# Value products over four query blocks, W_o and layer norm inside the last head, one tile for both remainders

### What does this kernel compute?

```python
x = x + mamba(layernorm(x))      # 512 channels, 16 states
x = x + ffn(layernorm(x))
x = x + attention(layernorm(x))  # 16 heads of 128, causal, b=1, t=1024
x = x + ffn(layernorm(x))        # the same weights again

def attention(x):
    ...
    logits = einsum('bhtd,bhds->bhts', q, k) * scale
    weights = softmax(logits + mask)
    out = einsum('bhts,bhsd->bhtd', weights, v)
    return out.reshape(b, t, h * dh) @ Wo + bo

def ffn(x):                      # weights are lut[idx], 256 -> 688 -> 256
    h = silu(x @ gate.T) * (x @ up.T)
    return h @ down.T
```

### What does the change do?

A slab of the value products now covers four query blocks instead of two in the first fifteen heads, with the second K unit and the first W_o unit at other steps. The last head keeps slabs of two. In it, W_o units and layer norm of finished tokens run as units; the rest of them run between the first tiles of gate and up. The 48 remaining columns of gate and of up lie in one stationary tile, at 0 and at 64, so that one product makes both. The second feed-forward's weights are loaded during the last head.

```diff
+        late_units = {4: [("O", NP - 1, 0)], 5: [("O", NP - 1, 1)], 6: [("N", 0)], 7: [("O", NP - 1, 2), ("N", 1)]}
+        last_units = {0: ("N", 2), 1: ("O", NP - 1, 3), 3: ("N", 3)}
+        WIDE = 2 * (NH - 1)
+        def slab(n):
+            h, i = divmod(n, NT)
+            if h < NH - 1:
+                return 2 * h + i // 4, i // 4 * 4, 4
+            return WIDE + i // 2, i // 2 * 2, 2
+
+        def slab_done(n):
+            return n >= 0 and (n % 4 == 3 if n < NT * (NH - 1) else n % 2 == 1)
...
         def step_units(n):
...
-            if i in (0, 2) and h + 1 < NH:
-                units.append(("K", h + 1, i // 2))
-            for t in {1: (0,), 3: (1,), 5: (2,), 7: (3,)}.get(i, ()):
+            if i in (0, 1) and h + 1 < NH:
+                units.append(("K", h + 1, i))
+            for t in {2: (0,), 3: (1,), 5: (2,), 7: (3,)}.get(i, ()):
                 if st < NT and r >= 1:
                     units.append(("O", r - 1, t))
                 if st >= NT and r + 1 < NP:
                     units.append(("V", r + 1, t))
+            if h == NH - 1:
+                units += late_units.get(i, [])
...
         def load_ffn_weights(e, f):
             for i in range(2):
-                if f == 1 and i == 1:
-                    e.wait_ge(pv_made, NH * NT // 2)
+                if f == 1 and i == 0:
+                    e.wait_ge(pv_made, WIDE)
...
         def gate_up(e, f, k, sides=(0, 1)):
...
             for g in sides:
-                mm = product(e, psum[0:MW[m], f_slot(k) + g], [
-                    (cut(wgu, slice(None), kt, slice(g * INTER + m * P, g * INTER + m * P + MW[m])),
+                at, rows = (g * FULL + m * P, P) if m < FM - 1 else (2 * FULL, UP_AT + FREM)
+                if g and m == FM - 1:
+                    continue
+                mm = product(e, psum[0:rows, f_slot(k) + g], [
+                    (cut(wgu, slice(None), kt, slice(at, at + rows)),
...
         def pe_ffn(e, f):
...
                     gate_up(e, f, k)
+                if f == 1 and k in last_units:
+                    pe_unit(e, last_units[k])
...
             def values(n):
                 h, i = divmod(n, NT)
-                s = n // 2
+                s, first, count = slab(n)
...
-                product(e, acc, [(vh(j), cut(pT_pair, slice(None), j, slice(None))) for j in range(i)], last=False)
-                mm = product(e, acc[:, P:SLAB], [(vh(i), cut(pT_pair, slice(None), i, slice(P, SLAB)))], first=False)
+                product(e, acc, [(vh(j), cut(pT_pair, slice(None), j, slice(0, count * P)))
+                                 for j in range(first + 1)], last=False)
+                for d in range(1, count):
+                    mm = product(e, acc[:, d * P:count * P],
+                                 [(vh(first + d), cut(pT_pair, slice(None), first + d, slice(d * P, count * P)))],
+                                 first=False, last=d == count - 1)
...
-                if n % 2 == 0 and n:
+                if slab_done(n - 1):
                     values(n - 1)
             values(NH * NT - 1)
-            for t, u in enumerate(last_units):
-                unit(u)
-                if t >= 2:
-                    turn_normed(e, 3, t - 2)
-            turn_normed(e, 3, 2)
-            turn_normed(e, 3, 3)
...
         def dve_ffn(e, f):
...
+                if f == 1 and k in last_units:
+                    dve_unit(e, last_units[k])
+                if f == 1 and k == 1:
+                    last_statistics(e, 3)
+                if f == 1 and k == 2:
+                    ln_normalise(e, 3, 3)
...
         def dve_attention(e):
...
+                p = n - (NH - 1) * NT
+                if p in (4, 5, 7):
+                    last_statistics(e, (4, 5, 7).index(p))
+                if p in (5, 6):
+                    ln_normalise(e, 3, p - 5)
             value_lo(NH * NT - 1)
-            dve_layer_norm(e, 3, lambda i: (unit_done, unit_no[("O", NP - 1, i // 2)] + 1),
-                           lambda i: None if i % 2 else unit(("O", NP - 1, i // 2)))
+            ln_normalise(e, 3, 2)
```

More of the change, by code:

```diff
@@ L28 @@
 INTERMEDIATE = 688
+GATE_UP = 1392
 EPS = 1e-5
@@ L73, in hybrid_block @@
     assert R == P and NT == 8 and KD == 2 and CT == 4 and NB == 2 and NS == 16 and NLUT == 16
+    UP_AT, FULL = P // 2, (FM - 1) * P
+    assert GATE_UP == 2 * FULL + UP_AT + FREM and FREM <= UP_AT
     MW = [min(P, INTER - m * P) for m in range(FM)]
@@ L137, in hybrid_block @@
         bp = cursor(building, rings_at)
-        BW = INTER // 2
+        BW = GATE_UP // 4
         KG, RG = 4, 32
@@ L198, in decay_at @@
             return psum[:, 4 + j] if j < CT else decay[j % 3]
-        late = (top - 4 * (KD * 2 * INTER + FM * DM) * 2 - 64) // 32 * 32
+        late = (top - 4 * (KD * GATE_UP + FM * DM) * 2 - 64) // 32 * 32
         assert late >= shared
@@ L206, in hybrid_block @@
         fw = cursor(late)
-        wgu = fw.pair("wgu", [P, KD, 2 * INTER])
+        wgu = fw.pair("wgu", [P, KD, GATE_UP])
         wdn = fw.pair("wdn", [P, FM, DM])
@@ L232, in hybrid_block @@
         q = [ap_.pair(f"q{i}", [P, TOK]) for i in range(2)]
-        pT = [ap_.pair("pT0", [P, NT, SLAB])]
+        wide_at = ap_.at
+        pT_wide = [ap_.pair("pT0", [P, NT // 2, BANK])]
+        pT_last = cursor(wide_at).pair("pT_last", [P, NT, SLAB])
         qstage0 = cursor(first, ap_.at).tile("qstage0", [P, HH, NH, HTOK])
@@ L238, in hybrid_block @@
         qstage = [qstage0, cursor(late).tile("qstage1", [P, HH, NH, HTOK])]
-        pT.append(cursor(top - 2 * 4 * NT * SLAB).pair("pT1", [P, NT, SLAB]))
+        pT_wide.append(cursor(top - 2 * 4 * NT * BANK).pair("pT1", [P, NT, BANK]))
         q_raw = [xn[:, i * NT // 2:(i + 1) * NT // 2].rearrange("p t c -> p (t c)").rearrange(
             "p (c t) -> p c t", c=NH) for i in range(2)]
-        wgu_dram = [nc.dram_tensor(f"wgu_dram{i}", [P, KD, 2 * INTER], F32, kind="Internal").ap() for i in range(2)]
+        wgu_dram = [nc.dram_tensor(f"wgu_dram{i}", [P, KD, GATE_UP], F32, kind="Internal").ap() for i in range(2)]
         wdn_dram = [nc.dram_tensor(f"wdn_dram{i}", [P, FM, DM], F32, kind="Internal").ap() for i in range(2)]
@@ L330, in hybrid_block @@
         for kt in range(KD):
-            for g in range(2):
-                for c in range(0, INTER, BW):
-                    builds.append((wgu_dram, (slice(None), kt, slice(g * INTER + c, g * INTER + c + BW)), P, BW))
+            for c in range(0, GATE_UP, BW):
+                builds.append((wgu_dram, (slice(None), kt, slice(c, c + BW)), P, BW))
         for m in range(FM):
@@ L359, in all_spilled, with turned_home @@
                 e.wait_ge(spilled[i], 32 * ((NBUILD + 2 - i) // 3))
+        late_units = {4: [("O", NP - 1, 0)], 5: [("O", NP - 1, 1)], 6: [("N", 0)], 7: [("O", NP - 1, 2), ("N", 1)]}
[8 more added lines that the diff above has]
+            return n >= 0 and (n % 4 == 3 if n < NT * (NH - 1) else n % 2 == 1)
+        SLABS = WIDE + NT // 2
+        def turned_home(s):
+            return pT_wide[s % 2] if s < WIDE else (pT_last, v2[0])[s % 2]
         def step_units(n):
@@ L378, in hybrid_block @@
         first_units += [("K", 0, s) for s in range(NB)] + [("V", 0, t) for t in range(NT // 2)]
-        last_units = [("O", NP - 1, t) for t in range(NT // 2)]
         all_units = list(first_units)
@@ L384, in hybrid_block @@
             all_units += units_at[n]
-        all_units += last_units
+        all_units += last_units.values()
         unit_no = {u: k for k, u in enumerate(all_units)}
-        hi_no = {u: k for k, u in enumerate(u for u in all_units if u[0] in "KV")}
+        hi_no = {u: k for k, u in enumerate(u for u in all_units if u[0] in "KVN")}
         wq_chunk = lambda u: u[1] * 4 + u[2] // 4
@@ L394, in hybrid_block @@
             loop_jobs += units_at[n]
-            if n % 2 == 0 and n:
-                loop_jobs.append(n // 2 - 1)
-        loop_jobs.append(NH * NT // 2 - 1)
+            if slab_done(n - 1):
+                loop_jobs.append(slab(n - 1)[0])
+        loop_jobs.append(SLABS - 1)
+        loop_jobs += last_units.values()
         job_no = {job: m for m, job in enumerate(loop_jobs)}
@@ L415, in unit_bank @@
                 return k % 6
-            if k < len(first_units):
-                return 4 + k % 4
-            return last_units.index(u)
+            return 4 + k % 4
         def wait_unit_bank(e, k):
@@ L620, in turn_normed, with turn_tokens @@
                 e.wait_ge(ln_lo, 4 * L + g - 1)
+            turn_tokens(e, psum[:, 6 + g % 2], g).then_inc(ln_turned, 1)
+        def turn_tokens(e, acc, g):
             for t in range(2):
                 for k in range(KD):
-                    mm = e.transpose(psum[:, 6 + g % 2, (2 * t + k) * P:(2 * t + k + 1) * P],
+                    mm = e.transpose(acc[:, (2 * t + k) * P:(2 * t + k + 1) * P],
                                      xn[:, 2 * g + t, k * P:(k + 1) * P], ident[:])
-            mm.then_inc(ln_turned, 1)
```

(200 more changed lines are left out.)

### Where does the old version spend its time?

One profiled execution on the slowest core, in us unless ns is written; L12 is line 12 of the kernel. 1 busy time (PEld: TensorE's weight loads), 2 busy tenths in 40 slices (PEclk: granted clock), 3 DMA queues, 4 the chain that ended last, 5 costly groups with the idle time before them and its releaser, 6 DMA issues.

```text
span 892.6 us, 16339 instructions
## 1 busy us (share of the span) xinstructions
PE 819.5 (92%) x6056; PEld 708.8 (79%) x6056; DVE 656.9 (74%) x1115; ACT 522.6 (59%) x993; POOL 463.8 (52%) x516
## 2 busy tenths in 40 slices
PE   5779779889789899997999999999999999997898
PEld 3557568668777678886989999999999989997677
DVE  6998999999997756557666667666667666675654
ACT  6567999999993221135655556555565655654222
POOL 4330689989993702516555465554555555532100
PEclk9999999999999999999999999999999999999999
DMA  7435541211110300581011110011111011201100
GB/s 246 160 123 160 183 155 48 66 49 48 48 36 1 118 24 25 185 322 30 19 37 48 36 49 29 8 49 36 49 36 37 13 36 48 76 1 63 65 24 25
DMA packets 29742, 62.77 MB, mean 70 GB/s; under 512 B 2688, under 2 KB 15776, under 8 KB 29152
## 3 DMA queue, kind: packets, MB, share of 16 engines
q1 hardware_dynamic: 29664, 61.72, 21.0%
HBM read 47.92 MB, written 13.80 MB: 69 GB/s over the span
## 4 chain that ended last, share of the span: by engine, by line
PE 61%; POOL 8%; DVE 6%; ACT 5%; issue 5%; POOLq 0%; ACTq 0%; DVEq 0%
PE psum L313 18%; PE psum L314 17%; PE psum L315 17%; POOL weighted L1977 7%; PE psum L994 6%; ACT decay L1215 2%; DVE neg_max L1749 1%; PE psum L981 1%; ACT probs L1337 1%; DVE oT_lo L1769 1%; ACT oT_hi L1354 1%; ACT scaledT L1234 1%; DVE hid_lo L1715 1%; DVE stats L1420 0%; DVE f_tanh L1667 0%
## 5 line engine op out<-in xcount | busy, mean ns | idle before, releaser
L1882 POOL TENSOR_SCALAR probs<-probs,row_inv 128x128 f32<-128x128 f32 (+7 forms) x128 | 96.4, 753 | 182.6 <-DVE row_inv L1755 182.5
L1977 POOL TENSOR_TENSOR weighted<-states,rows 128x512 f32<-128x512 f32 x128 | 155.2, 1248 | 7.6 <-DVE states L1608 5.7
L1348 ACT ACTIVATE pT_hi<-psum 128x512 fp32r<-128x512 f32 (+1 forms) x192 | 87.3, 490 | 100.7 <-PE psum L994 100.7
L1337 ACT ACTIVATE probs<-psum,neg_max 128x128 f32<-128x128 f32 (+7 forms) x128 | 95.1, 743 | 24.1 <-DVE neg_max L1749 19.9
L1763 DVE TENSOR_TENSOR pT_lo<-psum,pT_hi 128x512 fp32r<-128x512 f32 (+1 forms) x192 | 100.6, 552 | 11.3 <-ACT pT_hi L1348 10.1
L1749 DVE TENSOR_REDUCE neg_max<-psum 128x1 f32<-128x128 f32 (+7 forms) x128 | 95.6, 747 | 7.8 <-PE psum L981 7.3
L732 PE MATMUL psum<-ident,scaledT 128*128 128x128 f32 x496 | 80.4, 286 | 19.9 <-DVE states L1608 13.1
L1215 ACT ACTIVATE decay<-dt,aneg 128x512 f32<-128x512 f32 x124 | 88.5, 713 | 7.1 <-DVE states L1608 6.8
L994 PE MATMUL psum<-ident,probs 128*128 128x128 f32 x576 | 85.3, 275 | 6.6 <-DVE pT_lo L1763 5.8
L313 PE MATMUL psum<-pT_hi,v_hi 128*128 128x256 f32 x320 | 89.7, 280 | 1.6 <-DVE pT_lo L1763 1.6
L315 PE MATMUL psum<-pT_hi,v_lo 128*128 128x256 f32 x320 | 90.1, 282 | 0.0
(11 more groups left out here) (199 smaller groups left out, 2264.6 us busy)
## 6 DMA issues: line engine op xcount, KB each, us to landing
rows<-bc_dram SPq DMA_DIRECT2D x33, 256.0 KB, 3.2
xn<-q_dram SPq DMA_DIRECT2D x16, 512.0 KB, 4.5
idx<-in_indices SPq DMA_DIRECT2D x8, 688.0 KB, 4.4
wq_raw<-in_Wq SPq DMA_DIRECT2D x8, 512.0 KB, 3.9
q_dram<-qstage SPq DMA_DIRECT2D x1, 4096.0 KB, 13.4
q_dram<-qstage SPq DMA_DIRECT2D x1, 3072.0 KB, 12.6
wgu_hi<-wgu_dram SPq DMA_DIRECT2D x2, 1376.0 KB, 6.8
wgu_lo<-wgu_dram SPq DMA_DIRECT2D x2, 1376.0 KB, 8.8
```

Of the source, the lines that this page charges most:

```text
L1337: nc.scalar.activation(dst, src, ACT.Exp, bias=neg_max[:, h, i:i + 1], accum_out=row_sum[:, h, i:i + 1]).then_inc(exp_done, 1)
L1977: nc.gpsimd.tensor_tensor(weighted[c], state(j), rows[s % 3][:], ALU.mult).then_inc(weighed, 1)
```

### What were the times without the change?

| | us |
|---|---|
| median of 3 runs (range) | 893.28 (893.13 to 893.89) |
| profiled execution, its own time | 894.44 |
| its span | 892.6 |
| TensorE busy over the span | 819.5 |
| VectorE, ScalarE, GpSimd busy | 656.9, 522.6, 463.8 |
| TensorE busy from 480 to 780 us (heads) | 299.16 of 300 |
| TensorE busy from 800 to 820 us (last head) | 16.44 of 20 |
| TensorE busy from 820 to 835 us (W_o, layer norm) | 9.75 of 15 |
| last matmul of the last value product starts | 820.45 |

### Faster or slower?

Run time went up by 0.97%.

The change makes the kernel slower: 902.05 us median (901.58 to 902.84, 4 runs) against 893.41 us (893.13 to 893.89, 4 runs) of the kernel before, a ratio of 1.0097 with a 95% interval of 1.008 to 1.0115. The profiled execution took 901.58 us with a span of 899.7 us, so the two traces are 7.1 us apart.

A forecast was written before the change was run, and what follows sets the result against it. TensorE, nearly gapless through the heads, was taken as the bound, so matmul time and its waits count. Value products -5.4, remainder tile -5.6, tail -8 and new waits +17.9 gave -1.1 us: 892.2 us, range 882 to 903.

The forecast's parts named there:

- The main cause of the slowdown: Step 6 of each head loses its value product, so TensorE waits before step 7's transposes: 17.9 us against the change.
- The narrower claim on matmul time: Value products of fifteen heads: thirty-six wider matmuls instead of sixty save about 0.36 us a head, 5.4 us in all.
- 5.6 us for the remainder tile: Both feed-forwards: the remainder tile drops 24 matmuls of 512 columns, saving 5.6 us.
- The tail's first part: After the heads: W_o and layer norm fill waits of the last head, so gate and up start 8.8 us earlier.
- its price on the second feed-forward: Units put among gate and up cost 2.2 us, against 1.4 us of slow clock avoided.
- The strongest case for slower: Statistics and residual adds stall the last head's softmax: tail gives 2 us, not 8; waits 0.3 us longer; 903 us.

### Why was the prediction wrong?

The prediction was 892.2 us, slightly faster; the kernel took 902.05 us, 8.6 us slower than before.

**The main cause of the slowdown was named, but outweighed in the sum.** With slabs of four query blocks, step 6 of every head but the last lost its value product and got nothing in its place. TensorE arrived at the eight transposes of step 7 before the softmax of that step was through row maximum, exponential, reciprocal, normalisation and the freeing of the transposes' bank. The prediction expected waits of 1.6 us in heads whose steps are filled with V projections, 0.65 us in heads filled with W_o, about 2 us in head 0, 17.9 us in all. The trace shows 1.67 us and 0.81 us (1.09 in one), and TensorE's waits through the heads rose from 2.8 to 20.2 us, by 17.4 us. That the totals agree so well is in part luck. In head 0 only 0.61 us ahead of step 7 is new; the 2.00 us that TensorE waits there ahead of step 6 stood in the kernel before as 2.28 us. The W_o heads made up for it: their transposes start 0.35 us after the normalisation has ended (641.41 against 641.06), and the profile names the low copy that frees their bank, which the sum did not hold. The proof of the cause is the order of the units (the projections that fill TensorE between its dependent steps): with the same wide slabs, and the units of steps 3 and 5 moved to steps 5 and 6, the waits fell to 5.5 us and the time from 902.05 to 887.05 us. With the value products alone put back to two query blocks the kernel took 889.37 us. (The kernel before took 894.75 us beside these two, 893.41 beside the changed kernel.)

**The narrower claim on matmul time nearly held.** Thirty-six wide matmuls for sixty narrow ones were to save 0.36 us a head. A pair of heads in mid-run takes 55.20 us after and 53.33 us before (two normalisations apart); 1.67 + 0.81 = 2.48 us of that is new waiting, so the saving is 2.48 - 1.87 = 0.61 us a pair, 0.30 a head. Over fourteen heads the stretch grew by 13.8 us where the sum held 12.2 us. The smaller saving accounts for 0.8 us of the difference. A lower granted clock in the first heads covers the rest (0.92 against 0.96 from 415 to 460 us): the kernel with the product of the remainder tile issued twice has the same heads, kept 0.96 there, and took 386.66 us for them where the changed kernel took 387.87 us, with 1.1 us of the difference between the normalisations of step 7 in heads 0 and 1.

**The step that failed outright: 5.6 us for the remainder tile.** The sum held 13.6 us for tail and tile (8 and 5.6) and 12.5 us against it for the value products. With the value products alone put back, tail and tile brought 5.4 us: 8.2 us of the error of 9.7 us (1.1 us faster forecast, 8.6 us slower measured) lie there, and most of them in the tile. The prediction counted the 24 dropped matmuls as time, because TensorE is busy through both feed-forwards. It did not look at what ends the waits there. In the first feed-forward TensorE already waited 1.36 us for the layer norm of the second half and 1.17 us for the last hidden tile; these waits grew to 2.93 and 2.57 us. In the second, a new wait of 1.36 us for the last hidden tile took the second half's saving. Only one of four savings of 1.4 us was left, and the clock took about that much back: after the longer wait for the layer norm the next seven matmuls of the first feed-forward run at half rate, and the product of its last hidden tile starts 1.1 us later than before the change (333.38 against 332.24). Issuing the tile's product twice gave 902.62 us, against 902.05 with one.

**The tail's first part was right, its price on the second feed-forward too low.** W_o and layer norm inside the last head brought gate and up nearer: 35.39 us after the normalisation of step 7 in head 14, against 43.08 before. That is 7.7 us, where 8.5 were in the sum (8.8, and what head 14 was to save, less its wait). The first products ran at full clock, as foreseen (0.23 us instead of 0.43 a matmul). But the second feed-forward did not shrink by 2.0 us (2.2 us for the rest of W_o and layer norm put among its first tiles, against 2.8 of tile and 1.4 of clock); it took 0.6 us more. What was put there took about 2.4 us, with a further wait of 0.68 us for the last layer norm, and half the tile's gain went into the wait of 1.36 us named above.

Set side by side by stretch: up to head 0 the sum said -2.8 and the trace +0.4; fourteen heads +12.2 and +13.8; head 14 to gate and up -8.5 and -7.7; the rest -2.0 and +0.6. The misses of 3.2 and 2.6 us, in the two stretches that hold the feed-forwards, are the larger part of the error. The strongest case for slower was put at 903 us, close to the time, but by another way: it had the statistics and residual adds stall the last head, so that the tail brings 2 us instead of 8; gate and up came 7.7 us nearer all the same.

### What carries over to other kernels?

When a product is made wider by issuing it less often, look at the steps that lose it: where an engine in order then has less work than the chain of the other engines takes, the saving in instruction cost (here 0.30 us a head) is small beside the wait (0.8 to 1.7 us), and moving a unit that is already there repairs it. Before counting dropped matmuls as time, read which wait ends the stretch they stand in; an engine that already waits there, if only for 1.2 us as here, turns the whole saving into waiting. Read the slack of the other engines' chain too: one of the three lost savings went into a wait of 1.36 us that did not exist before. A saving ahead of a wait can even cost clock, as it did in the first feed-forward here.

### What did the runs show of the hardware?

Making work shorter ahead of a wait brought TensorE's clock down. Windows from 300 to 310 us, in the first feed-forward, of the kernel before, the changed one, and the one with the remainder's product doubled (granted clock is the third number from the end):

```profile
300.00:310.00 10.00, 7.76 (x38) 5.83 (x36) 7.97 (x13) 3.34 (x6) 9.67 (x8) 1.00 0.39 131
```

```profile
300.00:310.00 10.00, 7.40 (x25) 5.68 (x26) 6.27 (x9) 2.25 (x5) 9.67 (x8) 0.83 0.37 131
```

```profile
300.00:310.00 10.00, 7.90 (x37) 5.87 (x36) 7.97 (x12) 3.34 (x6) 9.75 (x8) 1.00 0.41 131
```

After a wait of 2.93 us the following 512-column matmuls start 0.43 us apart (302.75, 303.18), half of full speed, so at 1.2 GHz instead of 2.4; after waits of 1.36 and 1.24 us they do not. The two other kernels with a single product of the remainder tile waited 2.65 us at this place and fell to 0.83 too. The length of one wait does not settle it: after 2.57 us in the same feed-forward the granted clock from 333 to 346 us was 1.00 in the changed kernel and 0.87 in the one with the value products put back, and in head 0, where TensorE waits 2.28 us before the change and 2.00 after it, it was 0.83 and 0.66 from 415 to 425 us. The many waits of 0.8 to 1.7 us in the heads left the clock at 1.00 from 480 to 780 us.

At a granted clock of 1.00 an fp32r matmul started 0.12 us after the one before it at 256 columns, 0.175 at 384 and 0.23 at 512. The Trainium skill, page "TensorE: Matmul & The Clock Gate", section "Back-to-back issue gap", gives the isolated gap of a warm matmul as its columns at 2.4 GHz and 2.5 ns; an estimate by that page is 0.109 us at 256 and 0.216 us at 512, and the trace agrees within 0.02 us, with somewhat more per instruction. The same section of the Trainium skill puts the sustained spacing in a stream of weight loads and matmuls at 131 ns for 512 columns; in this trace, where every matmul has its weight load, it is 0.23 us, and the measurement decides.
